# Probabilities turned in blocks on VectorE one slot late, a new order at a group's end, and zeros expanded once, in a decoder kernel

**Profile.** How to read it: one execution, slowest core, us unless ns; L and a number is a source line. 1 busy time by engine, 2 the same in 40 slices (tenths; PEclk the granted TensorE clock), 3 DMA queues, 4 the chain that set the end, 5 groups by cost and what they waited for, 6 DMA issues and landing times.

```text
span 759.9 us, 11191 instructions
## 1 busy us (share of the span) xinstructions
PE 737.2 (97%) x3718; PEld 614.3 (81%) x3718; DVE 511.0 (67%) x685; ACT 384.4 (51%) x962; POOL 308.1 (41%) x317
## 2 busy tenths in 40 slices
PE   7999999999999999999999999999999979999994
PEld 6888888888888888888888888888887757888873
DVE  7557836864675567457736773676258878888887
ACT  4355436443563554265526543553456565656542
POOL 4452314322331332152304322422244644689885
PEclk9999999999999999999999999999999999999997
DMA  9412033202322040203023101302720002212102
GB/s 300 117 57 80 1 107 110 79 38 68 119 70 84 23 162 17 96 27 142 0 86 110 59 28 39 110 28 68 255 78 1 1 1 57 83 42 77 28 12 110
DMA packets 44351, 56.44 MB, mean 74 GB/s; under 512 B 7432, under 2 KB 26056, under 8 KB 44328
## 3 DMA queue, kind: packets, MB, share of 16 engines
q1 hardware_dynamic: 44328, 56.15, 22.7%
HBM read 45.26 MB, written 10.88 MB: 74 GB/s over the span
## 4 chain that ended last, share of the span: by engine, by line
PE 87%; DVE 5%; POOL 2%; issue 2%; ACT 2%; DMA 0%; POOLq 0%; ACTq 0%; DVEq 0%
PE psum L454 20%; PE psum L456 20%; PE psum L455 20%; PE psum L588 7%; PE psum L647 5%; PE psum L648 5%; PE psum L597 3%; PE psum L670 2%; PE psum L669 2%; DVE stats L1143 1%; PE psum L460 1%; PE psum L474 1%; ACT probs L859 1%; POOL o_sum L1103 1%; DVE xprobs L1252 1%
## 5 line engine op out<-in xcount | busy, mean ns | idle before, releaser
L1057 POOL TENSOR_TENSOR probs<-probs,rowinv 128x512 f32<-128x512 f32 x64 | 71.2, 1113 | 304.1 <-DVE rowinv L1332 304.1
L859 ACT ACTIVATE probs<-probs,negmax 128x128 f32<-128x128 f32 x256 | 99.8, 391 | 60.6 <-DVE negmax L1319 60.6
L454 PE MATMUL psum<-xt_hi,wq_hi 128*128 128x512 f32 x256 | 104.4, 408 | 0.0
L852 ACT CAST pt_hi<-psum 128x512 fp32r<-128x512 f32 x64 | 37.6, 587 | 128.2 <-PE psum L597 128.2
L454 PE MATMUL psum<-wo_hi,at_hi 128*128 128x512 f32 x256 | 100.3, 392 | 0.5 <-DVE at_lo L1352 0.5
L456 PE MATMUL psum<-xt_hi,wq_lo 128*128 128x512 f32 x256 | 100.2, 391 | 0.0
L455 PE MATMUL psum<-xt_lo,wq_hi 128*128 128x512 f32 x256 | 99.9, 390 | 0.0
L456 PE MATMUL psum<-wo_hi,at_lo 128*128 128x512 f32 x256 | 99.7, 389 | 0.0
L455 PE MATMUL psum<-wo_lo,at_hi 128*128 128x512 f32 x256 | 99.6, 389 | 0.0
L1352 DVE TENSOR_TENSOR at_lo<-psum,at_hi 128x512 fp32r<-128x512 f32 x64 | 44.1, 689 | 72.0 <-ACT at_hi L887 72.0
L764 ACT ACTIVATE qt<-psum 128x512 f32<-128x512 f32 x64 | 38.0, 594 | 75.8 <-PE psum L456 74.1
(11 more groups left out here) (145 smaller groups left out, 1628.1 us busy)
## 6 DMA issues: line engine op xcount, KB each, us to landing
wq_raw<-in_L_attn_w_q SPq DMA_DIRECT2D x8, 1024.0 KB, 5.5
wo_raw<-in_L_attn_w_o SPq DMA_DIRECT2D x8, 1024.0 KB, 7.7
unpacked_w<-u_q SPq DMA_DIRECT2D x8, 688.0 KB, 3.0
gw<-unpacked_w SPq DMA_DIRECT2D x20, 256.0 KB, 3.4
unpacked_w<-u_q SPq DMA_DIRECT2D x6, 512.0 KB, 2.6
u_q<-in_L_ffn_gate_qweight SPq DMA_DIRECT2D x8, 344.0 KB, 7.2
u_q<-in_L_ffn_up_qweight SPq DMA_DIRECT2D x8, 344.0 KB, 3.8
u_q<-in_L_ffn_down_qweight SPq DMA_DIRECT2D x10, 256.0 KB, 3.4
```

The source lines that it names most:

```text
L454: pe.matmul(dst, a_hi, b_hi, start=start, stop=False)
L859: e = act.activation(probs[:, t % 2, j, :], probs[:, t % 2, j, :], ACT.Exp, bias=negmax[:, t % 2, j:j + 1], accum_out=rowsum[:, t % 2, j:j ...
L1057: pool.tensor_tensor(probs[:, t % 2], probs[:, t % 2], rowinv[:, t % 2, :].unsqueeze(2).to_broadcast([P, HG, P]), ALU.mult).then_inc(prob_ ...
```

**Timings so far.**

| | before |
|---|---|
| median of 3 runs | 760.47 us (760.44 to 761.75) |
| profiled execution | 761.72 us, its span 759.9 us |
| TensorE (PE) busy | 737.2 us, 97% of the span |
| VectorE (DVE) busy | 511.0 us, 67% |
| ScalarE (ACT) busy | 384.4 us, 51% |
| GpSimd (POOL) busy | 308.1 us, 41% |
| chain of waits, by engine | PE 87%, DVE 5%, POOL 2%, issue 2%, ACT 2% |

**Task.**

```python
x = x + attn(layernorm(x))        # w_q, w_k, w_v, w_o; 8 groups of 4 query heads with one key and value head
x = x + xattn(ctx, ctx, layernorm(x))
x = x + ffn(layernorm(x))         # gate, up, down: 4-bit weights
# in attn:
scores = einsum('bqhgd,bkhd->bhgqk', q, k) * scale
scores = where(causal, scores, -inf)
probs = softmax(scores, axis=-1)
attn = einsum('bhgqk,bkhd->bqhgd', probs, v)
# in ffn:
q = qweight[k // 8, :] >> (k % 8 * 4) & 15
z = zeros[:, n // 8] >> (n % 8 * 4) & 15
w = q * s[g] - (z + 1) * s[g]
```

**Patch.** In the first 7 groups the transposes of the probabilities leave TensorE. VectorE turns them one slot later, in blocks of 32x32 from SBUF to SBUF; of the 16 blocks of each head it turns the 10 on and under the diagonal, four heads with one instruction, and the others stay zero. `pt_lo` moves from VectorE to GpSimd. The value product now runs two slots after its scores, the output projection three, and the sum into `xacc` four, so a group has 11 slots; the last three have the order shown below. The packed zero points are expanded once at the start into DRAM, and each strip's zeros are then loaded ready, so unpacking a strip takes two VectorE instructions and not four. The eighth group keeps its order.

```diff
-    FILL = {0: [0, 1], 1: [2, 3], 2: [4], 3: [5], 4: [6], 5: [7], 6: [8], 7: [9], 8: [10], 9: [11]}
-    TURN_V = {1: 1, 6: 0}
-    SLOTS = NB + 2
+    FILL = {0: [0], 1: [1, 2], 2: [3, 4], 3: [5], 4: [6], 5: [7], 6: [8], 7: [9], 8: [10], 10: [11]}
+    TURN_V = {2: 1, 6: 0}
+    UNPACK = {0: 1, 9: 2, 10: 3}
+    TURN, PV, OUT, ADD = 1, 2, 3, 4
+    SLOTS = NB + OUT
-    STEPS = 4
+    STEPS = 2
...
         # TensorE, a slot of the first 7 groups
+            def group(g):
+                for t in range(SLOTS):
+                    if t < NB:
+                        scores(g, t)
+                    for k, i in enumerate(FILL.get(t, ())):
+                        fill(g, i)
+                        if k == 0 and t in TURN_V:
+                            turn_values(g, TURN_V[t])
+                    if t == NB + 1:
+                        out_heads(g, t - OUT)
+                    if PV <= t < NB + PV:
+                        values(g, t - PV)
+                    if t >= OUT and t != NB + 1:
+                        out_heads(g, t - OUT)
...
         # ScalarE
+                    if TURN <= t < NB + TURN:
+                        u = t - TURN
+                        act.wait_ge(pt_turned, step + u + 1)
+                        act.wait_ge(pv_done, step + u + PRIME)
+                        act.copy(pt_hi[:], pt[:]).then_inc(pthi_ready, 1)
...
         # GpSimd
+                    if TURN <= t < NB + TURN:
+                        pool.wait_ge(pthi_ready, g * NB + t - TURN + 1)
+                        pool.tensor_tensor(pt_lo[:], pt[:], pt_hi[:].bitcast(F32), ALU.subtract).then_inc(ptlo_ready, 1)
...
         # VectorE
+            def whole_zeros():
...
+            whole_zeros()
             for b in range(BH, NB):
                 first_norm(b)
...
+            def turn_probs(g, t):
+                dve.wait_ge(prob_ready, g * NB + t + 1)
+                dve.wait_ge(ptlo_ready, g * NB + t + PRIME)
+                for i in range(P // QUAD):
+                    for j in range(i + 1):
+                        queries, keys = slice(i * QUAD, (i + 1) * QUAD), slice(j * QUAD, (j + 1) * QUAD)
+                        turned = dve.transpose(pt[keys, :, queries], probs[queries, t % 2, :, keys])
+                turned.then_inc(pt_turned, 1)
...
+            def group(g):
+                for t in range(SLOTS + 1):
+                    if t >= ADD:
+                        add_heads(g, t - ADD)
+                    if t < NB:
+                        if t >= 2:
+                            dve.wait_ge(pt_turned, g * NB + t - 1)
+                        mask(g, t)
+                    if TURN <= t < NB + TURN:
+                        turn_probs(g, t - TURN)
+                    if t == 0:
+                        unpack_step(g, 0)
+                    if t < NB:
+                        inverse(g, t)
+                    if t in TURN_V:
+                        values_second(g, TURN_V[t])
+                    if PV <= t < NB + 1:
+                        heads_second(g, t - PV)
+                    if t == NB + PV:
+                        heads_second(g, NB - 1)
+                    if t in UNPACK:
+                        unpack_step(g, UNPACK[t])
```

More of the change, by code:

```diff
@@ L341, in load_w, with strip_parts @@
                 sp.dma_start(dst[:], src()).then_inc(ld_w[kind], 16)
+            def strip_parts(i):
+                if i < 2 * HC:
+                    m, c = divmod(i, HC)
+                    zeros = zeros_gu[m].rearrange("p k -> (p k)").rearrange("(c n) -> c n", n=INTER)
+                    return [((gate_q, up_q)[m][c * P // NIBBLES:(c + 1) * P // NIBBLES], zeros[c:c + 1], P, k * INTER // 2,
+                             k * INTER // 2, INTER // 2) for k in range(2)]
+                zeros = zeros_d[:].rearrange("p k -> (p k)").rearrange("(c n) -> c n", n=H)
+                c0 = 2 * (i - 2 * HC)
+                if c0 + 1 < NT:
+                    return [(down_q[c * P // NIBBLES:(c + 1) * P // NIBBLES], zeros[c:c + 1], P, 0, (c - c0) * H, H)
+                            for c in (c0, c0 + 1)]
+                w = width(c0)
+                return [(down_q[c0 * P // NIBBLES:(c0 * P + w) // NIBBLES], zeros[c0:c0 + 1], w, k * H // 2, k * H // 2,
+                         H // 2) for k in range(2)]
             def load_strip(i):
                 r = i % 2
[L348 to L362, removed]
+                for q, _, rows, at, to, n in strip_parts(i):
                     sp.dma_start(u_q[0:rows, r, to:to + n],
@@ L365, in load_strip, with load_zeros @@
                                  ).then_inc(ld_u[r], 16)
-                    sp.dma_start(u_z[0:rows, r, to // NIBBLES:(to + n) // NIBBLES],
-                                 z[:, at // NIBBLES:(at + n) // NIBBLES].to_broadcast([rows, n // NIBBLES])
-                                 ).then_inc(ld_u[r], 16)
+            def load_zeros(i):
+                for _, z, rows, at, to, n in strip_parts(i):
+                    sp.dma_start(u_zn[0:rows, to:to + n], z[:, at:at + n].to_broadcast([rows, n])).then_inc(ld_zn, 16)
             def store_strip(i):
@@ L391, in _ @@
                     load_w("q", 0)
+            for m, z in enumerate((gate_z, up_z, down_z)):
+                sp.dma_start(z_packed[0:z_rows[m // 2], m, :],
+                             z.rearrange("a b -> (a b)").rearrange("(p k) -> p k", k=WORDS)).then_inc(ld_z, 16)
             load_w("o", 0)
@@ L397, in _ @@
             sp.dma_start(d_s16[:], down_s[:]).then_inc(ld_s, 16)
+            sp.wait_ge(z_ready, 4)
+            for m in range(2):
+                sp.dma_start(zeros_gu[m], z_whole[0:z_rows[0], m].rearrange("p a b -> p (a b)")).then_inc(st_z, 16)
+            sp.dma_start(zeros_d[:], z_whole[0:z_rows[1], 2].rearrange("p a b -> p (a b)")).then_inc(st_z, 16)
+            sp.wait_ge(st_z, 16 * 3)
+            load_zeros(0)
             for g in range(NG):
@@ L578, in turn_third, with scores @@
                     turn_tile(third_bank(b), xm[:, b % 2, :]).then_inc(ln_turned[2], 1)
-            def group(g, more):
+            def scores(g, t):
                 step, blocks = g * NB, g * NBLK + FIRST_BLOCKS
-                for t in range(SLOTS if more else SLOTS - 1):
-                    if t < NB:
[L585 to L592, removed]
+                pe.wait_ge(masked, step + t + PRIME)
+                pe.wait_ge(proj_out, blocks + (0 if t < BH else len(HBLK)))
+                for j in range(HG):
+                    mm = pe.matmul(psum[:, BK_S, j * P:(j + 1) * P],
+                                   qt[:, j, t * P:(t + 1) * P], kt[:, t * P:(t + 1) * P],
+                                   start=True, stop=True)
+                mm.then_inc(score_done, 1)
@@ new lines, in turn_values, with fill @@
+            def turn_values(g, n):
+                pe.wait_ge(proj_out, g * NBLK + FIRST_BLOCKS + BLOCKS.index(("v", n)) + 1)
+                pe.wait_ge(vt_lo, g * NH + (2 - n))
+                turn_v()
+            def fill(g, i):
+                blocks = g * NBLK + FIRST_BLOCKS
+                unit, n = BLOCKS[i]
+                k = HBLK.index(unit)
+                pe.wait_ge(w_lo, g * UNITS + (k + 1 if n == 1 else FIRST_UNITS + HG + k + 1))
+                pe.wait_ge(proj_out, blocks + i - 1)
+                project(unit, n, BK_PROJ[i % 2])
@@ new lines, in values @@
+            def values(g, u):
+                step = g * NB
+                pe.wait_ge(ptlo_ready, step + u + 1 + PRIME)
+                pe.wait_ge(vt_lo, g * NH + (1 if u < BH else 2))
+                pe.wait_ge(atlo_ready, step + u + PRIME)
+                passes(psum[:, BK_PV, :], v_hi[:, u, :], v_lo[:, u, :],
+                       pt_hi[:].rearrange("p a b -> p (a b)"), pt_lo[:].rearrange("p a b -> p (a b)"),
+                       True, True).then_inc(pv_done, 1)
+            def group(g):
+                for t in range(SLOTS):
+                    if t < NB:
+                        scores(g, t)
[9 more added lines that the diff above has]
+                        out_heads(g, t - OUT)
@@ L593, in group, with last_group @@
+            def last_group():
+                step = LAST * NB
+                for t in range(LAST_SLOTS):
+                    if t < NB:
+                        scores(LAST, t)
+                    if t >= 1:
                         u = t - 1
@@ L598, in group @@
                         mm.then_inc(pt_done, 1)
[L599 to L631, removed]
+                    if t == LAST_TURN_V:
+                        turn_values(LAST, 1)
+                    for i in LAST_FILL.get(t, ()):
+                        fill(LAST, i)
+                    cross_scores(t - AT_SIM)
@@ L633, in _ @@
+                    if t >= EARLY:
+                        out_heads(LAST, t - 2)
+                    if t >= 1:
+                        values(LAST, t - 1)
+                    if 2 <= t < EARLY:
+                        out_heads(LAST, t - 2)
+                    turn_third(t - AT_NORM3)
```

(212 more changed lines are left out.)

90 lines of the change are left out of this document (37 added, 53 removed).

**Forecast.** TensorE, busy 97% of the span, was taken to bound the attention stage. From 760.5 us, minus 20 for transposes, plus 7 for group ends, 1 for expansion and 1 for late zeros: 749, rounded to 748 us, range 741 to 757.

**After the run.** Run time went down by 2.2%.

The changed kernel takes 743.48 us (median of 4 runs, 743.42 to 744.9) beside 760.46 us of the kernel before in the same runs: ratio 0.9777, 95% interval 0.976 to 0.9794. It is faster by 17.0 us.

What follows compares the result with a forecast made beforehand.

Steps and rivals of the forecast that it cites:

- That TensorE's order is the time, and what leaves it leaves the time: Attention stage: TensorE, busy 97% of the span without waits inside the groups, sets the time; work removed from it shortens that.
- The transposes are worth 20 us, 0.36 us a slot: TensorE's transposes, holding it from 301.86 to 302.22 in the slot shown, leave: 56 x 0.36 = 20 us off.
- this switch: On TensorE, the late start of the work behind scores or transposes; it may go too, so 749 was rounded to 748.
- A new wait at each group's end, 1.0 us, 7 us in all: Slots 8 and 9: block 6's output product waits for VectorE to add block 5's; 1.0 us, 7 us over seven groups.
- 1 us for the expansion of the zeros at the start: Four short instructions ahead of a normalisation that TensorE takes up just in time may cost 1 us more.
- 1 us for a late load of zeros: A late load of zeros could hold VectorE at a group's start; 1 us allowed in all.
- A block transpose near 0.22 us, VectorE at 541 us: VectorE's 560 block transposes, priced from a 217 ns cast, cost 123 us; VectorE then stands near 541 us, 71%.
- Room of two to three us behind the turned block: The extra slot between turning on VectorE and use leaves the turned block two to three us of room.
- the danger that the prediction named: Block transposes at 0.6 us: VectorE needs 755 us, paces every slot, kernel about 800 us; any slower result had chance 0.08.
- The unpacking counted only as 54 us of VectorE's time: The two unpacking steps that go were counted as 54 us taken off VectorE's time.

**Why the prediction was right, and which terms were off.**

The kernel went from 760.46 to 743.48 us because TensorE, busy for 97% of the span and hardly ever waiting inside the groups, lost the transposes of the probabilities from its order. Put back as idle work that waits for nothing, the same 56 times four transposes cost 27.0 us (770.49 us); put back as real work where they find their data ready, 26.6 us (770.04 us). That is the gain in full; 7.6 us of it were given back at the ends of the groups, where output products now wait for VectorE.

- *That TensorE's order is the time, and what leaves it leaves the time:* right, shown by both of these runs; in the first, the work put back waits for nothing.
- *The transposes are worth 20 us, 0.36 us a slot:* too small. A slot with one projection shrank from 7.49 to 7.03 us, 0.46 us, and 56 x 0.46 = 26 us. Over the seven groups, from the first scores of the first to those of the eighth, it is 25.4 us: 501.9 us before, and 476.5 us with the new waits at the groups' ends taken away. The 0.36 us was read from the start of the first transpose to the start of the next matmul. The scores ahead of the transposes gave 0.07 us more, since TensorE came from one to the other later than it comes from the scores to a projection, and matmuls behind them about 0.03 us. The prediction allowed for this switch only in rounding its sum from 749 to 748 us. The distance from one slot to the next would have given the whole price in one reading. This term, 5.4 us too small, is the main reason why the forecast of 748 us lay 4.5 us too high.
- *A new wait at each group's end, 1.0 us, 7 us in all:* right in place and cause, and close in size: 1.1 us. Two output products back to back share one PSUM bank, and the second waits for VectorE's addition of the first. With the second product on another bank the kernel took 735.88 us, 7.6 us less.
- *1 us for the expansion of the zeros at the start:* about half. The turning of the values (`vt`) that follows the first projections on TensorE starts at 33.35 us and not at 32.81, of which 0.07 us were there before the expansion begins.
- *1 us for a late load of zeros:* nothing. VectorE's list of waits has no line for them.
- *A block transpose near 0.22 us, VectorE at 541 us:* wrong, 302 ns and 565.6 us. The transposes came out 46 us dearer (168.9 us for 123), and about 23 us of that came back because the two unpacking instructions that stayed became shorter, which the prediction did not foresee: that was luck (last section). The miss did not reach the time, since VectorE's work still fitted into a slot: mask, maximum, ten transposes, inverse, the low part of the head outputs and the addition make 0.69 + 0.69 + 3.02 + 0.18 + 0.68 + 0.69 = 5.95 us of 7.03.
- *Room of two to three us behind the turned block:* about right. In the group from 172.67 us the low part of the turned block is ready 0.95 to 3.8 us before its value product, 2.2 to 3.0 us for blocks 2 to 5. The room is not large. With all 16 blocks of each head turned and not only the 10 on and under the diagonal, at 303 ns each, VectorE needs 7.8 us a slot and the kernel took 809.0 us. That is the danger that the prediction named, a VectorE that sets the pace of every slot and a kernel of about 800 us. It tied this to 0.6 us a block and 755 us of VectorE's time; in fact 665 us of it, at 4.8 us of turning a slot (as if each of ten blocks took 0.48 us), were enough, because the work has to fit slot by slot and not into the whole span. So the danger begins earlier than the prediction said.
- *The unpacking counted only as 54 us of VectorE's time:* its part is larger. With the zeros unpacked by VectorE in slots 0 to 7 as before, and everything else as changed, the kernel took 766.28 us, 22.8 us more and slower than before the change. VectorE then comes late with the turned blocks, and GpSimd's low part of them takes up to 2.64 us beside the unpacking and not 1.3 us; by the durations along the chain, TensorE's waits need the two together. Whether fewer steps or their other places made the difference was not separated. With the turning on TensorE, the expanded zeros and the new order gained nothing (770.04 us).

The sum by measured terms: the transposes 25.4 us (501.9 to 476.5 us over seven groups), less 7.9 us at the group ends (476.5 to 484.4 us with the waits; 7.6 us by the medians), less 0.5 us at the start, is 17.0 us, which is what was measured. In the prediction's own sum, 749.5 us before it was rounded, the transposes were 5.4 us too small, the group ends about 0.8 us too small, the start 0.5 us and the zeros 1 us too large: 749.5 - 5.4 + 0.8 - 0.5 - 1 = 743.4 us. The mechanism was right; the size of its largest term was not.

**What to carry to other kernels.**

When one engine is busy all the time and hardly waits, price a piece of its work by the distance from one repetition to the next, with its neighbours in it, and not by the piece's own start and end. When work is moved to an engine with room, see whether it fits into each slot of the engine that sets the pace: 82% busy over the span was already too much here. A new order should be read for two products in a row on one PSUM bank, because the second waits for whoever empties it; here a second bank was worth 7.6 us. And a wait put down to one engine can have two causes, the engine that starts late and the one that runs slower beside another: compare the durations along the chain with those of a run that does not wait.

**What the runs showed of the hardware that was not expected.**

The two unpacking instructions that stay on VectorE became shorter without any change to them: the subtraction of the zeros, 128x1376, took 2685 to 2694 ns before and takes 1582 to 1595 ns after; the shift took 936 to 1978 ns and takes 926 to 928 ns. The timelines show GpSimd beside them. Before, the subtraction began 0.05 us after a subtraction of GpSimd had begun; after, in the first slot of a group, VectorE was first, and GpSimd's multiplication, 1.04 us in the median, took 2.44 us.

Before:

```profile
276.73 1.29 POOL L1041 TENSOR_TENSOR wv_lo<-wv_raw,wv_hi 128x512 fp32r<-128x512 f32 x1 [0.64 <-ACT wv_hi L752]
276.78 2.69 DVE L1285 SCALAR_TENSOR_TENSOR u_q<-u_q,u_zn 128x1376 fp32r<-128x1376 int32 x1
```

After:

```profile
384.66 1.59 DVE L1411 SCALAR_TENSOR_TENSOR u_q<-u_q,u_zn 128x1376 fp32r<-128x1376 int32 x1
384.71 2.44 POOL L1148 TENSOR_TENSOR probs<-probs,rowinv 128x512 f32<-128x512 f32 x1 [14.19 <-DVE rowinv L1448]
```

Whichever of the two began later is longer by about the time that the other still ran: 2.69 - 1.59 = 1.10 us beside 1.24 us left of GpSimd's instruction, and 2.44 - 1.04 = 1.40 us beside 1.54 us left of VectorE's. The Trainium skill says in "SBUF — State Buffer", section "SBUF: two separate sides", that VectorE and GpSimd share one pair of ports as an exclusive lock: whichever starts first, a GpSimd instruction or one of VectorE that reads two inputs from SBUF or runs in a mode that uses both ports, holds it for the whole instruction, and the other is blocked. The trace agrees, with these four rows. The effect reaches the kernel's time: in the kernel with all four unpacking steps on VectorE, GpSimd's low part took 1.27 to 2.64 us and not 1.27 to 1.30, and all fourteen waits that TensorE has for it come behind ones of 2.6 us. How many of that kernel's 22.8 us this overlap costs was not tested, as no run changed it by itself.
